# A pipelined two-attention audio layer: 640-column rows in the stacks, frames loaded last, new slot tables

**Profile.** The page is one execution under the profiler, slowest core; times in us unless marked ns, Lnnn a source line. Parts: engine busy times, 40 slices in busy tenths (PEclk is TensorE's granted clock), DMA queues, the critical chain, the costliest instruction groups (busy, mean ns, idle before and its releaser), DMA issues.

```text
span 2708.2 us, 68538 instructions
## 1 busy us (share of the span) xinstructions
PE 2534.9 (94%) x26322; PEld 1909.3 (71%) x26322; DVE 2106.2 (78%) x3794; ACT 1621.3 (60%) x3134; POOL 1186.5 (44%) x2059
## 2 busy tenths in 40 slices
PE   5799999999999999999999999999999999999985
PEld 4466777777777777777777777777777777777663
DVE  3688888888888888888888888888888888887630
ACT  1355666665666665666666566666656666765643
POOL 3114443455543445554344555434455534444433
PEclk6899999999999999999999999999999999999987
DMA  3323343333334334333323423432342343333121
GB/s 85 73 72 76 78 102 85 78 93 93 82 83 102 77 76 103 85 82 91 94 76 86 102 75 83 99 93 74 88 102 74 83 102 86 77 93 76 41 53 32
DMA packets 111154, 223.90 MB, mean 83 GB/s; under 512 B 18832, under 2 KB 38864, under 8 KB 110800
## 3 DMA queue, kind: packets, MB, share of 16 engines
q1 hardware_dynamic: 110832, 219.53, 33.0%
HBM read 49.22 MB, written 31.23 MB: 30 GB/s over the span
## 4 chain that ended last, share of the span: by engine, by line
PE 71%; DVE 13%; ACT 6%; issue 4%; POOL 4%; SPq 1%; DMA 1%; POOLq 0%; DVEq 0%; ACTq 0%
PE ring L610 15%; PE product L630 12%; PE product L634 10%; PE scores L594 6%; PE ring L697 5%; DVE prob L877 5%; PE ring L701 5%; PE scores L595 5%; DVE most L830 4%; PE ring L672 3%; PE ring L680 3%; POOL hh L1013 2%; DVE stat L906 1%; DVE parts L917 1%; PE ring L690 1%
## 5 line engine op out<-in xcount | busy, mean ns | idle before, releaser
L739 ACT ACTIVATE prob<-ring 128x512 f32<-128x512 f32 (+3 forms) x1600 | 868.8, 590 | 415.9 <-PE ring L610 373.2
L827 DVE MAX8 top<-scores 128x8 f32<-128x626 f32 (+1 forms) x640 | 495.1, 803 | 196.2 <-PE scores L595 191.1
L830 DVE TENSOR_REDUCE most<-scores 128x1 f32<-128x626 f32 (+1 forms) x640 | 490.1, 799 | 125.3 <-PE scores L595 120.4
L630 PE MATMUL product<-prob,val 128*32 128x256 f32 (+1 forms) x7680 | 528.3, 347 | 2.9 <-DVE prob L877 2.4
L634 PE MATMUL product<-prob,ones 128*32 128x256 f32 (+1 forms) x7680 | 516.1, 340 | 0.0
L877 DVE SCALAR_TENSOR_TENSOR prob<-prob 128x1024 f32<-128x1024 f32 (+3 forms) x480 | 476.8, 1026 | 19.1 <-ACT prob L739 19.1
L1049 POOL TENSOR_TENSOR gz<-gz,h_old 128x640 f32<-128x640 f32 x32 | 49.3, 1541 | 851.4 <-ACT gz L770 851.4
L889 DVE RECIPROCAL stage<-stage 128x128 f32<-128x128 f32 (+1 forms) x320 | 290.8, 918 | 120.3 <-ACT stage L749 120.2
L634 PEld LDWEIGHTS product<-prob,ones 128*32 128x32 f32 (+1 forms) x7680 | 239.6, 110 | 110.7 <-issue 0.9
L630 PEld LDWEIGHTS product<-prob,val 128*32 128x32 f32 (+1 forms) x7680 | 195.6, 109 | 154.4 <-issue 24.1
L749 ACT COPY stage<-product 128x512 f32<-128x512 f32 (+1 forms) x192 | 97.3, 507 | 262.9 <-PE product L634 262.9
(11 more groups left out here) (140 smaller groups left out, 5025.9 us busy)
## 6 DMA issues: line engine op xcount, KB each, us to landing
stack1a<-parts SPq DMA_DIRECT2D x192, 156.5 KB, 3.7
stack1b<-parts SPq DMA_DIRECT2D x192, 156.5 KB, 3.7
stack2a<-parts SPq DMA_DIRECT2D x192, 156.5 KB, 3.7
stack2b<-parts SPq DMA_DIRECT2D x192, 156.5 KB, 3.6
spill<-hx SPq DMA_DIRECT2D x32, 640.0 KB, 5.9
hxp<-spill SPq DMA_DIRECT2D x32, 640.0 KB, 4.7
expert<-experts SPq DMA_DIRECT2D x32, 514.5 KB, 3.5
h_old<-h SPq DMA_DIRECT2D x32, 320.0 KB, 3.6
```

The source lines that it names most:

```text
L630: pe.matmul(product[h * DK:(h + 1) * DK, 0, 0:n_c], val[a][0:m, j, h * DK:(h + 1) * DK], weights[:, h, :], start=(j == 0), stop=False)
L739: act.activation(prob[0:m, plan.place_in(phase, b, BLOCKS, RING), heads[0]:heads[-1] + 1, 0:n_c], ring[0:m, n % BANKS, 0:len(heads) * n_c] ...
L827: dve.max(top[0:m, k, :], src).then_inc(scores_free, 1)
L830: dve.tensor_reduce(most[0:m, k:k + 1], src, AX.X, ALU.max, negate=True).then_inc(scores_free, 1)
```

**Old kernel.**

| what | value |
|---|---|
| median of 3 runs | 2712.59 us (2708.88 to 2715.41) |
| profiled execution | 2709.97 us |
| its span in the profile | 2708.2 us |
| PE (TensorE) busy | 2534.9 us, 94% |
| DVE (VectorE) busy | 2106.2 us, 78% |
| ACT (ScalarE) busy | 1621.3 us, 60% |
| POOL (GpSimd) busy | 1186.5 us, 44% |
| DMA queue q1, share of 16 engines | 33.0% |
| one `stack` DMA: size, time to landing | 156.5 KB, 3.6 to 3.7 us |

**Task.**

```python
h = tok(x)                                  # [32, 626, 128]
x1 = layernorm(h)
# attention 1: keep a query's 5 best scores
scores = q1 @ k1.T / sqrt(32)               # 4 heads, 626 x 626
kth = top_k(scores, 5)[0][..., -1:]
local = softmax(where(scores >= kth, scores, -inf)) @ v1 @ Wo1.T + bo1
# attention 2: all scores
glob = softmax(q2 @ k2.T / sqrt(32)) @ v2 @ Wo2.T + bo2
h = h + layernorm(x1 + glob) * gamma + beta
# feed-forward: 128 -> 512 -> 128, gelu, then a last 128 x 128 and gelu
h = h + ffn(layernorm(h))
```

**Patch.** The rows of `parts` and of the four stacks become 640 columns long (`CP`) instead of 626 (`C`); the 14 added columns are set to zero once and sent with the rest. The load of the next frames (`xt`) moves from the middle of SyncE's order to the end of an iteration. All tables of slots get other numbers. The diff is cut to its core; the tables `V_AT`, `O_AT`, `I_AT` and `D_AT` change likewise, and the counts of the semaphore for the start rise by one.

```diff
     UNITS = {
         X: {
-            0: [("v2", -2, 1), ("rows2", -2, 0)],
-            3: [("next", -4, 1)],
-            9: [("turn_n", -3, 0)],
-            11: [("mix", -3, 0)],
-            13: [("turn_n", -3, 1)],
-            14: [("up", -3, 0)],
-            15: [("v1", 0, 0), ("q2", -1, 0), ("rows2", -2, 1)],
-            18: [("up", -3, 1)],
-            20: [("k2", -1, 0), ("mix", -3, 1)],
...
-            37: [("up", -3, 7)],
-            38: [("rows1", 0, 0)],
+            4: [("v2", -2, 1)],
...
+            36: [("up", -3, 7)],
+            37: [("rows1", 0, 0)],
         },
         Y: {
-            6: [("mdct", 2, 0)],
-            9: [("turn", 1, 0)],
-            10: [("turn", 1, 1)],
-            14: [("q1", 1, 0)],
-            15: [("wo2", -2, 0)],
-            16: [("wo2", -2, 1)],
-            20: [("q1", 1, 1)],
-            21: [("mdct", 2, 1)],
-            22: [("k1", 1, 0)],
+            0: [("mdct", 2, 0)],
+            1: [("v1", 0, 1)],
+            7: [("turn", 1, 0)],
+            9: [("wo2", -2, 0)],
+            14: [("wo2", -2, 1), ("turn", 1, 1)],
+            15: [("down", -3, 0)],
+            19: [("q1", 1, 0)],
+            20: [("q1", 1, 1), ("k1", 1, 0)],
+            22: [("down", -3, 1), ("rows1", 0, 1)],
             23: [("k1", 1, 1)],
-            26: [("down", -3, 0), ("v2", -1, 0)],
-            31: [("down", -3, 1)],
-            36: [("rows1", 0, 1)],
-            37: [("next", -3, 0)],
+            25: [("mdct", 2, 1)],
+            32: [("next", -3, 0)],
+            36: [("v2", -1, 0)],
+            39: [("rows2", -1, 0)],
         },
...
     S_AT = (
-        (2, 6, 6, 8, 8, 11, 11, 14, 15, 20, 20, 21, 22, 22, 24, 29, 29, 32, 34, 39),
-        (0, 1, 3, 5, 8, 8, 11, 11, 18, 18, 22, 22, 23, 24, 26, 27, 29, 34, 34, 40),
+        (0, 4, 5, 6, 7, 10, 12, 13, 14, 18, 20, 23, 25, 28, 29, 30, 31, 32, 34, 34),
+        (0, 0, 1, 1, 2, 4, 8, 9, 10, 11, 14, 18, 18, 20, 21, 23, 26, 33, 36, 39),
     T_AT = (
-        (4, 4, 4, 6, 7, 8, 10, 10, 12, 16, 18, 20, 22, 24, 24, 26, 28, 29, 31, 32, 37, 37, 37, 38, 39),
-        (3, 4, 10, 11, 11, 14, 15, 16, 18, 19, 19, 23, 24, 24, 26, 30, 32, 32, 34, 37, 42, 42, 42, 42, 44),
+        (2, 2, 3, 5, 5, 6, 6, 7, 8, 13, 13, 14, 15, 18, 20, 25, 26, 29, 31, 32, 32, 37, 37, 37, 37),
+        (2, 5, 9, 10, 12, 13, 15, 16, 17, 23, 23, 25, 28, 28, 28, 31, 33, 34, 37, 37, 39, 41, 41, 41, 41),
     )
 
-    M_AT = (9, 13, 16, 23, 23, 23, 31, 36, 36, 38, 40, 40, 40, 48, 48)
+    M_AT = (10, 17, 20, 23, 25, 27, 32, 34, 37, 38, 38, 39, 42, 42, 43)
...
     JOBS = {
         X: {
-            12: [("limits2", -2, 1)],
-            30: [("limits1", 0, 0)],
-            39: [("limits1", 0, 1)],
+            1: [("limits2", -2, 1)],
+            9: [("stats_h", 1, 0)],
+            32: [("limits1", 0, 0)],
+            34: [("limits1", 0, 1)],
+            38: [("gelus", -3, 0)],
         },
         Y: {
-            0: [("gelus", -3, 0)],
-            20: [("stats_hh", -2, 0)],
-            29: [("limits2", -1, 0)],
-            31: [("stats_h2", -2, 0)],
-            37: [("stats_h", 2, 0)],
+            14: [("stats_hh", -2, 0)],
+            26: [("limits2", -1, 0)],
+            29: [("stats_h2", -2, 0)],
         },
     }
...
-        parts = sb("parts", [P, 4, C], F32R)
+        parts = sb("parts", [P, 4, CP], F32R)
         hi = (parts[:, 0, :], parts[:, 2, :])
         lo = (parts[:, 1, :], parts[:, 3, :])
 
 
-        stack = [[sb(f"stack{a}{n}", [KT, 2, H, C], F32R) for n in "ab"] for a in (1, 2)]
...
-                    sp.dma_start(stack[a][n][KS:KT, 1, :, :].bitcast(F32), gT[0:2 * H, :, :]).then_inc(choice_in, 16)
+                    sp.dma_start(stack[a][n][KS:KT, 1, :, 0:C].bitcast(F32), gT[0:2 * H, :, :]).then_inc(choice_in, 16)
...
                 if plan.has(it, 0):
                     send_limits(it, 0, 0, 0)
-                if plan.has(it, 3):
-                    computed(sp, it, 2, "mdct", 1)
-                    sp.sem_inc(passed, 1)
-                    sp.dma_start(xt[:], xT[it.index + 3]).then_inc(x_in, 16)
                 if plan.has(it, -4):
...
                 if plan.has(it, -1):
                     send_limits(it, 1, 0, -1)
+                if plan.has(it, 3):
+                    computed(sp, it, 2, "mdct", 1)
+                    sp.sem_inc(passed, 1)
+                    sp.dma_start(xt[:], xT[it.index + 3]).then_inc(x_in, 16)
...
-            pool.wait_ge(prep_g, 4)
+            pool.memset(parts[:, :, C:CP].bitcast(F32), 0.0).then_inc(prep_g, 1)
+            pool.wait_ge(prep_g, 5)
             pool.affine_select(out=ident[:], in_=ident[:], compare_op=ALU.not_equal, fill=1.0, base=0,
```

More of the change, by code:

```diff
@@ L83 @@
         X: {
-            0: [("v2", -2, 1), ("rows2", -2, 0)],
-            3: [("next", -4, 1)],
-            9: [("turn_n", -3, 0)],
-            11: [("mix", -3, 0)],
-            13: [("turn_n", -3, 1)],
-            14: [("up", -3, 0)],
-            15: [("v1", 0, 0), ("q2", -1, 0), ("rows2", -2, 1)],
-            18: [("up", -3, 1)],
-            20: [("k2", -1, 0), ("mix", -3, 1)],
[L93 to L98, removed]
-            37: [("up", -3, 7)],
-            38: [("rows1", 0, 0)],
-        },
-        Y: {
-            6: [("mdct", 2, 0)],
-            9: [("turn", 1, 0)],
-            10: [("turn", 1, 1)],
-            14: [("q1", 1, 0)],
-            15: [("wo2", -2, 0)],
-            16: [("wo2", -2, 1)],
-            20: [("q1", 1, 1)],
-            21: [("mdct", 2, 1)],
-            22: [("k1", 1, 0)],
+            4: [("v2", -2, 1)],
+            10: [("turn_n", -3, 0), ("v1", 0, 0)],
+            11: [("next", -4, 1), ("mix", -3, 0)],
+            15: [("rows2", -2, 1)],
+            18: [("turn_n", -3, 1), ("up", -3, 0)],
+            20: [("q2", -1, 0)],
+            22: [("k2", -1, 0), ("q2", -1, 1)],
+            26: [("k2", -1, 1)],
+            29: [("mix", -3, 1)],
+            30: [("up", -3, 1), ("up", -3, 2), ("up", -3, 3)],
+            32: [("up", -3, 4), ("up", -3, 5)],
+            34: [("up", -3, 6)],
+            36: [("up", -3, 7)],
+            37: [("rows1", 0, 0)],
+        },
+        Y: {
+            0: [("mdct", 2, 0)],
[7 more added lines that the diff above has]
+            22: [("down", -3, 1), ("rows1", 0, 1)],
             23: [("k1", 1, 1)],
-            26: [("down", -3, 0), ("v2", -1, 0)],
-            31: [("down", -3, 1)],
-            36: [("rows1", 0, 1)],
-            37: [("next", -3, 0)],
+            25: [("mdct", 2, 1)],
+            32: [("next", -3, 0)],
+            36: [("v2", -1, 0)],
+            39: [("rows2", -1, 0)],
         },
@@ L121 @@
     S_AT = (
-        (2, 6, 6, 8, 8, 11, 11, 14, 15, 20, 20, 21, 22, 22, 24, 29, 29, 32, 34, 39),
-        (0, 1, 3, 5, 8, 8, 11, 11, 18, 18, 22, 22, 23, 24, 26, 27, 29, 34, 34, 40),
+        (0, 4, 5, 6, 7, 10, 12, 13, 14, 18, 20, 23, 25, 28, 29, 30, 31, 32, 34, 34),
+        (0, 0, 1, 1, 2, 4, 8, 9, 10, 11, 14, 18, 18, 20, 21, 23, 26, 33, 36, 39),
     )
     T_AT = (
-        (4, 4, 4, 6, 7, 8, 10, 10, 12, 16, 18, 20, 22, 24, 24, 26, 28, 29, 31, 32, 37, 37, 37, 38, 39),
-        (3, 4, 10, 11, 11, 14, 15, 16, 18, 19, 19, 23, 24, 24, 26, 30, 32, 32, 34, 37, 42, 42, 42, 42, 44),
+        (2, 2, 3, 5, 5, 6, 6, 7, 8, 13, 13, 14, 15, 18, 20, 25, 26, 29, 31, 32, 32, 37, 37, 37, 37),
+        (2, 5, 9, 10, 12, 13, 15, 16, 17, 23, 23, 25, 28, 28, 28, 31, 33, 34, 37, 37, 39, 41, 41, 41, 41),
     )
-    M_AT = (9, 13, 16, 23, 23, 23, 31, 36, 36, 38, 40, 40, 40, 48, 48)
+    M_AT = (10, 17, 20, 23, 25, 27, 32, 34, 37, 38, 38, 39, 42, 42, 43)
     V_AT = (
-        (15, 15, 21, 21, 21, 24, 34, 34, 34, 34, 39, 39, 39, 41, 42),
-        (22, 25, 25, 32, 32, 34, 34, 40, 40, 42, 46, 46, 48, 51, 51),
+        (13, 17, 24, 24, 24, 28, 28, 35, 35, 35, 41, 42, 42, 42, 42),
+        (28, 28, 30, 30, 30, 37, 37, 37, 41, 41, 43, 45, 47, 47, 47),
     )
     O_AT = (
-        (22, 35, 42),
-        (32, 43, 54),
+        (25, 35, 47),
+        (31, 42, 51),
     )
     I_AT = (
-        (25, 33, 34, 34, 46),
-        (32, 45, 49, 51, 52),
+        (23, 24, 38, 39, 49),
+        (34, 42, 49, 49, 50),
     )
     D_AT = (
-        (33, 35, 48),
-        (47, 51, 58),
+        (28, 43, 50),
+        (50, 53, 57),
     )
@@ L303, in build @@
         x1T = sb("x1T", [P, CP])
-        parts = sb("parts", [P, 4, C], F32R)
+        parts = sb("parts", [P, 4, CP], F32R)
         hi = (parts[:, 0, :], parts[:, 2, :])
         lo = (parts[:, 1, :], parts[:, 3, :])
-        stack = [[sb(f"stack{a}{n}", [KT, 2, H, C], F32R) for n in "ab"] for a in (1, 2)]
+        stack = [[sb(f"stack{a}{n}", [KT, 2, H, CP], F32R) for n in "ab"] for a in (1, 2)]
         limit = [sb(f"limit{a}", [P, NT, 2 * H], F32R) for a in (1, 2)]
@@ L492, in _ @@
             sp.dma_start(row[:], rows_in.unsqueeze(0).broadcast_to((P, NROW, D))).then_inc(consts_in, 16)
-            alone(sp, prep_g, 7)
+            alone(sp, prep_g, 8)
             for a in (0, 1):
```

(8 more changed lines are left out.)

**Estimate beforehand.** The prediction took TensorE to bound the kernel; padding and the frames' move counted 0 us, the new tables 15 us (2.3 / 5 x 33), hence 2697 us, with 2667 to 2723 us in 8 of 10 cases.

**Effect.** Faster: a run takes 1.0% less time than it did.

The changed kernel took 2685.71 us (median of 4 runs, 2679.61 to 2688.49) against 2712.65 us (4 runs) of the kernel before: a ratio of 0.9897, 95% interval 0.9885 to 0.9909, or 27 us less. The span of its profiled execution is 2686.7 us, against 2708.2 us.

What follows compares the result with a forecast made beforehand.

Steps and rivals of the forecast that it cites:

- The bound: Whole kernel: TensorE bounds it, busy 388.32 us of a settled 400 us, with VectorE at 331.26 and ScalarE at 256.57.
- The chain: Second projection (1.00 us), ScalarE, GpSimd's sum (1.56 us), VectorE's statistics (1.07 us); tile maxima wait in these, TensorE with them.
- a fifth of the idle time: New tables, each iteration: they win a fifth of TensorE's 2.3 us idle, over 33 iterations 15 us.
- The count of 33: Number of iterations, some 33, by which the idle time won in one iteration was multiplied.
- the frames' load moves: 0 us: SyncE's queue: the load moves behind the others, its reader comes most of a phase later, stack DMAs start earlier: 0 us.
- padding: 0 us: Stack rows: alignment wins nothing on TensorE; 2.2% more bytes on queues one third busy, landing ahead of readers: 0 us.
- The rival: Statistics' new slot: VectorE waits out GpSimd's sum and ScalarE's copy; 1 us per iteration reaching TensorE gives 2745 us; slower 0.26.

**Why the prediction was right, and where not.**

The forecast was 2697 us, by a sum with one term: an iteration of 79.41 us holds about 2.3 us in which TensorE is idle, and the new tables win a fifth of it, 15 us in 33 iterations. The measured 2685.71 us, 27 us or 1.0% less than before, lies in the range of 2667 to 2723 us.

**The bound was right.** TensorE bounds the kernel, and most of the gain is TensorE's idle time: in an undisturbed iteration it fell from 2.33 to 0.84 us, and the iteration from 79.40 to 77.59 us.

**The main cause.** TensorE's waits for VectorE and ScalarE shrank, from 2.21 to 0.35 us in an iteration. The largest single one in the kernel before, 1.07 us, is for VectorE: TensorE could not reuse a bank of `ring` (its three banks of PSUM for projections and turned scores) until VectorE had split the last half of attention 1's keys into a high and a low part, and VectorE had three masks of 1.2 us in its order ahead of that split. In the new tables one mask is ahead of it, and the wait is 0.35 us. What the order of the masks alone is worth was shown in the old tables: with two of the three masks one slot later, and nothing else changed, the kernel took 2670.54 us instead of 2712.02 us. The other part is three waits for ScalarE, 1.14 us in an iteration before and none after. Of these, 0.64 us was for ScalarE's copy of the second projection. That the placing of this projection matters was shown in the new tables, with the limits sent ahead of the stack: with its first half moved into the slot of its second, where the statistics stand too, the kernel took 2701.16 us instead of 2661.53 us, and TensorE waited 0.35 us for the copy again. What ended the two waits for ScalarE's exponentials, 0.50 us, was not run apart.

**The chain was right at its start and wrong at its end.** The prediction had second projection, ScalarE, GpSimd's sum and VectorE's statistics, then row maxima that wait, and TensorE with them. In the kernel before no wait that the timeline marks in that iteration is for row maxima. The chain of waits (start, length, what) goes on from the statistics through maxima and the three masks to the split, and there TensorE waits:

```profile
1092.30 1.56 POOL hh L1013
...
1093.88 1.07 DVE stat L906 x5
...
1095.23 1.52 DVE most L830 x2
...
1097.99 3.40 DVE prob L877 x3
1101.40 0.39 DVE parts L917
...
1101.92 0.48 PE ring L610 x2
```

So the chain that the prediction read does end in the largest wait, but it named neither the masks nor the split.

**The size was off, and the hit is in part luck.** The term "a fifth of the idle time" was mis-sized twice, in opposite directions. An undisturbed iteration won 1.5 us of the 2.33 us of idle time, close to two thirds. The mean of 25 iterations became only 0.7 us shorter, as about 24 us were given back to a wait for a transfer, which the sum did not have. The count of 33 was high too: 26 iterations of the kernel before took 79.4 to 79.6 us. The 12 us between forecast and measurement are what is left of errors that offset each other.

**Where the gain was given back.** The new tables need a small transfer, the second half of attention 1's limits (bounds for each query that the turned scores need), sooner than before, and it stood behind a stack's twelve transfers of 160 KB in SyncE's order. In the kernel before its first reader came 15.9 us after the stack's first transfer went out, in the changed kernel 12.2 us after (the transfer went out at 1022 us in both). TensorE waited for it 0 to 1.75 us, and behind five of these waits its clock fell. With the limits sent ahead of the stack the kernel took 2661.53 us, 24.2 us less than the changed kernel and 50.5 us less than the kernel before.

**The step "the frames' load moves: 0 us" missed.** It was priced by when its reader comes; that the stack's transfers behind it start earlier was seen and put at nothing. The new tables place the second half of the transform, for which the load must wait, just ahead of the stack. With the load put back to its old place the kernel took 2853.89 us, 168 us more. So the new tables can't do without the move; what it does in the old tables was not run.

**The step "padding: 0 us" missed by little.** Nothing was won on TensorE, as said: sixteen weight loads took 1.86 us after 1.90 us. But without the padding the kernel took 2674.91 us, 10.8 us less. The 2.2% of bytes were called free as the queues were one third busy; that is a mean, and while a stack is sent the queues are full (a DMA share of 1.10 and 213 GB/s in a stretch of 4 us at 1811 us). The longer transfers delayed the limits behind them: TensorE waited 13.5 us for these in the run, and 7.5 us without the padding. With the limits ahead of the stack the padding's price fell to 4.5 us, within the intervals.

**The rival did not come.** The strongest way to a slower kernel was that VectorE waits for GpSimd's sum in its order, since the statistics now share a slot with the second half of the projection. In the changed kernel VectorE waited 4.0 us for it in the whole run, after 14.4 us before: with the first half done earlier, the sum is mostly ready when VectorE gets there. The mechanism is real, though: with both halves in that slot (and the limits ahead of the stack) VectorE waited 42.1 us for the sum, and TensorE waited for row maxima, 0.17 and 0.41 us in one iteration.

**What to carry to other kernels.**

Look for the largest wait of the engine that bounds the kernel, one iteration at a time, and then at what stands ahead of its releaser in the releaser's own order: two numbers that put two masks behind a split won 41.5 us, where the whole change won 27 us. In a single order of transfers, send what is small and soon needed ahead of what is large, and let no transfer that has to wait stand ahead of ready ones. When a mean over the run hides iterations of different length, compare the best with the worst: the difference is what a new wait gives back.

**What the runs showed of the hardware.**

A short wait of TensorE can cost several times itself. In the changed kernel's worst iteration it idled for 1.75 us at 1815.8 us, and the windows view of the stretch behind it (us, then busy us of TensorE, its weight loads, VectorE, ScalarE and GpSimd with instructions, granted clock, DMA share, GB/s) shows the clock at half for 8 us while TensorE was busy throughout:

```profile
1815.00:1819.00 4.00, 2.25 (x19) 1.75 (x12) 1.48 (x2) 0.40 (x1) 3.19 (x7) 0.83 0.41 127
1819.00:1827.00 8.00, 8.00 (x53) 5.71 (x54) 5.79 (x10) 3.35 (x7) 5.61 (x10) 0.50 0.20 49
1827.00:1831.00 4.00, 4.00 (x51) 3.29 (x51) 1.53 (x2) 2.97 (x7) 0.00 (x0) 0.89 0.01 4
```

A granted clock of 0.50 is the level of 1.2 GHz, 1.00 that of 2.4 GHz. The five settled iterations with a fall took 407.0 us in sum, 18.5 us more than five of 77.7 us; the waits for the limits in them were 5.2 us (0.31, 1.27, 0.72, 1.75 and 1.16 us), so most of the rest, some 13 us, is the clock. The length of a wait does not settle it: after 0.31 us the clock fell, after 1.12 us (at 957 us) it did not. In the kernel before, whose waits in the settled part were at most 1.1 us, it never fell there.

The Trainium skill, "TensorE: Matmul & The Clock Gate", section "HAM oscillation — how this bites in real kernels", tells of waits for DMA between groups of matmuls that bring the engine back to half clock. This trace agrees that a wait for a DMA stands ahead of each of these falls. The waits that the section tells of are about 3 to 5 us long; here falls came behind waits of 0.31 to 1.75 us, and on the length the measurement decides.

Transfers of one issuing engine were served in its order: with the second half of attention 1's limits ahead of the stack instead of behind, TensorE's wait for it went from 13.5 us in the run to none. The Trainium skill, "DMA: Bandwidth & Descriptors", section "Queues, rings and completion order", says that each DMA engine takes its descriptors in ring order; the run agrees with it.

Rows of 2560 bytes instead of 2504 brought the transfers nothing: a stack transfer took 3.8 us to land with 160.0 KB and 3.7 us with 156.5 KB.
